# Attention scores computed twice, the second time transposed with the peak in the contraction, in a vision kernel on one core

## The chip, the cores and the metric

The kernel runs on one core of one Trainium2 chip, in one launch. The time is the device time of one execution in microseconds (us). The engines are TensorE (PE, with its weight loads PEld), VectorE (DVE), ScalarE (ACT), GpSimd (POOL) and SyncE (SP, which here issues DMAs).

## The reference, cut to what matters

64 images of 3 x 256 x 256 pass three parts, all in float32. `edge` is a gray image and two Scharr filters, `attn` is an RWKV6 layer (mixes, four heads of 32, a scan with decay, a group norm and a gate), and the last part, which the change is about, picks 128 of 256 rows (`idx` of the largest gates, capacity 0.5) and does attention on them with 16 heads of 16:

```python
q = (attn_in @ Wq).reshape(B, C, H, dh)
k = (attn_in @ Wk).reshape(B, C, H, dh)
v = (attn_in @ Wv).reshape(B, C, H, dh)
scores = jnp.einsum('bqhd,bkhd->bhqk', q, k) / jnp.sqrt(jnp.float32(dh))
attn = jax.nn.softmax(scores, axis=-1)
o = jnp.einsum('bhqk,bkhd->bqhd', attn, v).reshape(B, C, D) @ Wo
```

The kernel takes T = 256 rows an image, C is 128 here.

## The kernel before

A unit is two images (IMG), so there are 32 units. Four streams of work exist: FRONT (gray, edges, layer norm), MIX (the mixes and projections), SCAN (the RWKV scan) and DEPTH (the attention on picked rows). `STEP` (L205) is one written order of all stages. Every engine walks through it and runs the stages in which it has a part, each for the unit that is `lag` steps back (L244, `SHIFT` at L236). So in one step each of the stages is run once, for up to six different units, and every engine works strictly in that order. `run_steps` (L254) writes out the first and last steps and loops over the rest, two steps a turn.

PSUM is one ring of eight banks. Each stage that fills banks takes the next ones in the order of `STEP` (`FILLS`, L219); `enter` (L1047) makes PE wait until the earlier user of a bank has been drained. `Slots.filled` and `Slots.drained` are what other engines wait for.

Attention in DEPTH, for the eight groups n of four heads of a unit: `score` (PE, L1259) multiplies q by k with a contraction of 32 rows of which 16 belong to the head (`q_par` holds q for even or odd heads and zeros in the other rows). Two groups, in two of the four groups of 32 rows of the array, alternate. `score` on DVE (L991) takes the row maxima (`peak`), `under_peak` on ACT (L761) writes peak minus score to E in SBUF, a head at a time, `turn` on PE (L1273, by the helper at L1067) transposes E into a bank, ACT takes exp of minus that (L773) into AT, with keys in the partitions, and `value` (L1246) multiplies AT by v and a column of ones. DVE divides (L1002).

Around it: `low_stage` (L1086) makes the low-rank input of the mixes; its second matmul has 32 output rows, for the gate. `level` (L1141) is the scan in seven levels, level 5 has output rows in two of the four strips of 32. On SP (L430) the constants are loaded first, then x of the first unit; `gray_stage` (L436) copies windows of rows of the gray image to other partitions, 10 DMAs an image, and then loads the next unit's x. The filters of PE (`edge`, L1056) read the windows. `keep` (L618) copies h into the buffer that the stage `scatter` had written out.

Of the kernel before, what the change touches and what calls it, by code (L numbers as in the profile page):

```python
# [26 lines left out]
P = 128  # L27
T = 256
D = 256
# [134 lines left out]
def window_moves():  # L164
# [32 lines left out]
D_TURN = lambda n: ("turn", n)  # L197
# [8 lines left out]
    (SCAN, "diag"), (DEPTH, "turn0"), (DEPTH, "turn1"), (SCAN, "norm"), (FRONT, "norm2"), (SCAN, "level0"), (DEPTH, "score2"), (SCAN, "totals"),  # L206
    (SCAN, "norm2"), (DEPTH, "under2"), (SCAN, "near0"), (DEPTH, "under3"), (DEPTH, "score3"), (SCAN, "near1"), (DEPTH, "value0"), (SCAN, "level1"),
    (MIX, "v"), (SCAN, "logit"), (SCAN, "near2"), (DEPTH, "turn2"), (DEPTH, "turn3"), (SCAN, "level2"), (MIX, "g0"), (DEPTH, "value1"),
    (SCAN, "level3"), (DEPTH, "key"), (DEPTH, "o_turn"), (FRONT, "turn"), (DEPTH, "y"), (DEPTH, "rank"), (SCAN, "near3"), (MIX, "shift"),
    (DEPTH, "gate"), (SCAN, "level4"), (DEPTH, "slot"), (DEPTH, "scatter"), (SCAN, "near4"), (MIX, "g1"), (MIX, "low"), (SCAN, "level5"),  # L210
    (DEPTH, "pick"), (SCAN, "near"), (MIX, "mus0"), (SCAN, "level6"), (MIX, "add0"), (SCAN, "keep"), (DEPTH, "select"), (MIX, "mus1"),
    (FRONT, "edge0"), (MIX, "add1"), (SCAN, "level7"), (FRONT, "edge1"), (SCAN, "av0"), (SCAN, "av1"), (SCAN, "gnorm0"), (FRONT, "gray"),
    (DEPTH, "q"), (MIX, "add4"), (FRONT, "norm"), (DEPTH, "k"), (MIX, "r"), (MIX, "w1"), (SCAN, "gnorm1"), (MIX, "mus4"), (SCAN, "o_turn"),
    (SCAN, "spread"), (DEPTH, "score0"), (MIX, "k"), (DEPTH, "under0"), (DEPTH, "score1"), (DEPTH, "under1"), (SCAN, "out"), (DEPTH, "v"),
    (MIX, "w2"),
# [15 lines left out]
FILLS |= {(DEPTH, f"score{m}"): [D_SCORE(n) for n in (2 * m, 2 * m + 1)] for m in range(PAIRS)}  # L231
FILLS |= {(DEPTH, f"turn{m}"): [D_TURN(n) for n in (2 * m, 2 * m + 1)] for m in range(PAIRS)}
# [44 lines left out]
def build(nc, a, units):  # L277
    with ExitStack() as ctx:
# [10 lines left out]
        earlier = sb("earlier", [P, 2, T])  # L289
        slot_no = sb("slot_no", [P, 1])  # L290
        head_of = sb("head_of", [P, NH])
        parity = sb("parity", [P, 2])
        band = sb("band", [WIN, 2, BLK])
        w_x0 = sb("w_x0", [P, FC, NMIX * R])
        w_x2 = sb("w_x2", [P, D])
# [1083 lines left out]
```

## Time and profile before

| | |
|---|---|
| median of 3 runs | 2237.73 us (2236.85 to 2237.82) |
| profiled execution: its time, its span | 2238.2 us, 2236.4 us |
| busy, PE, DVE, ACT, POOL | 91%, 71%, 66%, 48% of the span |
| weight loads | 62% of the span |
| mean granted clock of TensorE | 0.977 |
| matmul records | 31104 |
| DMA, all queues | 128.55 MB, mean 57 GB/s |

The engines overlap, so their shares do not add up. A float32 matmul is two records of PE, one with its load each; a transpose is one. In the 40 slices of the page PE is at 0, 5, 7 and 8 tenths in the first four, at nine tenths or more from the 5th to the 38th, and at 8 and 7 in the last two.

### The profile page before, as it was taken

The page shows a single profiled execution, that of the slowest core. Times are in us where ns is not written, and L with a number is a line of the kernel's source. Part 1 is how long each engine was busy: PE and PEld are TensorE (multiplying, and loading weights), DVE is VectorE, ACT ScalarE, POOL GpSimd, SP SyncE. Part 2 cuts the span into 40 slices and gives each one's busy share as a digit, 9 for nine tenths or more (in the row PEclk, how much of TensorE's full clock was granted, in tenths as well). Part 3 has the DMA queues.
Part 4 walks back from the last instruction along what each step waited for, and adds up shares of the span by engine and source line. Part 5 has one row for each costly group of instructions (what it writes and reads, how often), then busy time and mean ns, then how long its engine had stood idle before and what let it go on. Part 6 is the DMA issues. An engine that isn't in the chain of part 4 may idle for free.

```text
span 2236.4 us, 78318 instructions
## 1 busy us (share of the span) xinstructions
PE 2034.3 (91%) x31104; PEld 1385.3 (62%) x31104; DVE 1584.6 (71%) x2949; ACT 1481.2 (66%) x3233; POOL 1073.0 (48%) x1072
## 2 busy tenths in 40 slices
PE   0578999999999999999999999999999999999987
PEld 0145666666666766666666666666666666666665
DVE  0267777777777767777777777877677787777762
ACT  0356667677666777666667766766776677676664
POOL 1366544555454455555445545445554444554320
PEclk9799999999999999999999999999999999999998
DMA  4222222221122221112222111222212122210000
GB/s 125 75 68 58 63 70 69 61 69 39 55 59 68 69 61 59 43 56 63 70 69 61 49 52 54 65 70 65 66 33 60 58 69 69 61 41 11 11 12 20
DMA packets 128901, 128.55 MB, mean 57 GB/s; under 512 B 9052, under 2 KB 127516, under 8 KB 128540
## 3 DMA queue, kind: packets, MB, share of 16 engines
q1 hardware_dynamic: 128540, 123.34, 18.5%
q8 instruction: 276, 4.52, 0.8%
q14 instruction: 85, 0.70, 0.1%
HBM read 53.44 MB, written 16.78 MB: 31 GB/s over the span
## 4 chain that ended last, share of the span: by engine, by line
PE 74%; issue 7%; ACT 5%; POOL 3%; DVE 3%; DVEq 0%; ACTq 0%; POOLq 0%
PE ring_psum L1083 14%; PE ring_psum L1071 8%; PE ring_psum L1169 5%; PE ring_psum L1063 5%; PE ring_psum L1268 5%; PE ring_psum L1200 4%; PE ring_psum L1235 4%; PE ring_psum L1255 4%; ACT E L769 3%; PE ring_psum L1102 3%; PE ring_psum L1295 3%; PE ring_psum L1286 3%; PE ring_psum L1226 3%; PE ring_psum L1154 3%; PE ring_psum L1183 3%
## 5 line engine op out<-in xcount | busy, mean ns | idle before, releaser
L526 POOL TENSOR_TENSOR mixed<-mixed,xT 128x512 f32<-128x512 f32 x320 | 433.1, 1386 | 347.1 <-DVE mixed L873 347.1
L873 DVE SCALAR_TENSOR_TENSOR mixed<-ring_psum,vecs,delta 128x512 f32<-128x512 f32 x320 | 218.9, 741 | 85.3 <-PE ring_psum L1102 85.0
L769 ACT ACTIVATE E<-ring_psum,peak 128x128 f32<-128x128 f32 x1024 | 270.5, 409 | 4.7 <-DVE peak L999 4.6
L906 DVE TENSOR_TENSOR r_heads<-r_heads,totals 128x1024 f32<-128x1024 f32 x192 | 261.6, 1363 | 0.0
L518 POOL TENSOR_TENSOR delta<-xT 128x1024 f32<-128x1024 f32 x32 | 60.7, 1898 | 335.8 <-ACT xT L576 335.8
L1063 PE MATMUL ring_psum<-window,band 102*32 102x512 f32 x1024 | 127.0, 616 | 66.3 <-DMA window<-gray 66.3
L999 DVE TENSOR_REDUCE peak<-ring_psum 128x4 f32<-128x512 f32 x256 | 159.9, 674 | 15.7 <-PE ring_psum L1268 15.7
L1169 PE MATMUL ring_psum<-r_heads,rk 128*32 128x64 f32 x5632 | 157.1, 232 | 10.0 <-DVE r_heads L906 7.4
L904 DVE TENSOR_TENSOR rk<-rk,totals 128x256 f32<-128x256 f32 x192 | 121.4, 632 | 61.0 <-PE ring_psum L1169 57.3
L836 DVE TENSOR_TENSOR h<-xn,h 128x512 f32<-128x512 f32 x64 | 92.5, 1445 | 95.0 <-ACT xn L576 95.0
L1169 PEld LDWEIGHTS ring_psum<-r_heads,rk 128*32 128x32 f32 x5632 | 118.0, 112 | 52.4 <-issue 40.5
L548 POOL TENSOR_TENSOR near<-near_ident,diag 128x512 f32<-128x512 f32 x32 | 33.6, 1051 | 241.8 <-ACT diag L576 241.8
L1071 PE MATMUL ring_psum<-ident,E 128*128 128x128 f32 x1024 | 139.9, 290 | 8.2 <-ACT E L769 8.1
L576 ACT ACTIVATE AT<-ring_psum 128x512 f32<-128x512 f32 x256 | 137.9, 667 | 10.2 <-PE ring_psum L1071 10.1
L592 ACT ACTIVATE xn<-h,rstd 128x256 f32<-128x256 f32 x256 | 131.8, 600 | 17.1 <-POOL rstd L486 16.2
L665 ACT ACTIVATE g_silu<-ring_psum 128x512 f32<-128x512 f32 x64 | 38.2, 598 | 150.0 <-PE ring_psum L1083 150.0
L1071 PEld LDWEIGHTS ring_psum<-ident,E 128*128 128x128 f32 x1024 | 122.0, 149 | 18.1 <-ACT E L769 11.6
L1268 PEld LDWEIGHTS ring_psum<-kT,q_par 32*128 32x128 f32 x2048 | 112.4, 189 | 32.9 <-issue 30.5
L1268 PE MATMUL ring_psum<-kT,q_par 32*128 32x128 f32 x2048 | 130.3, 286 | 0.8 <-ACT kT L576 0.8
L1255 PE MATMUL ring_psum<-vA,AT 128*32 128x17 f32 x8192 | 95.4, 187 | 34.6 <-issue 31.7
L1255 PEld LDWEIGHTS ring_psum<-vA,AT 128*32 128x32 f32 x8192 | 84.9, 111 | 66.2 <-issue 49.5
L1083 PE MATMUL ring_psum<-mixed,w_x 128*128 128x512 f32 (+1 forms) x256 | 121.3, 605 | 4.8 <-DVE mixed L861 4.8
(136 smaller groups left out, 4814.0 us busy)
## 6 DMA issues: line engine op xcount, KB each, us to landing
x_in<-in_x SPq DMA_DIRECT2D x192, 256.0 KB, 4.6
window<-gray SPq DMA_DIRECT2D x256, 102.0 KB
window<-gray SPq DMA_DIRECT2D x256, 99.0 KB
out_h<-h SPq DMA_DIRECT2D x64, 256.0 KB, 2.2
window<-gray SPq DMA_DIRECT2D x128, 3.0 KB
earlier<-in_earlier SPq DMA_DIRECT2D x1, 256.0 KB
w_v<-in_w_v SPq DMA_DIRECT2D x1, 256.0 KB
w_g<-in_w_g SPq DMA_DIRECT2D x1, 256.0 KB
```

The source lines that it names most:

```text
L526: g.tensor_tensor(m, m, sel(u, xT)[:, f, :, 1:T + 1], ALU.add).then_inc(mixed_ready.sem, 1)
L576: s.activation(out, slots.bank(u, k)[:] if src is None else src, func, **kw).then_inc(slots.drain(u, k), 1)
L769: last = s.activation(E[n % 4][:, hh], depth.bank(u, k)[:, hh * C:(hh + 1) * C], ACT.Identity, scale=-1.0, bias=peak[:, n, hh:hh + 1])
L873: w.scalar_tensor_tensor(mixed[i % (NMIX - 1)][:, f], mix.bank(u, k)[:], x_bias(i, f), delta[:, f], ALU.add, ALU.mult).then_inc(mix.drain( ...
L906: w.tensor_tensor(r_right, r_right, view(t, at, [[0, NH], [2, blocks], [0, H]]), ALU.mult).then_inc(decayed.sem, 1)
L999: w.tensor_reduce(peak[:, n], scores, AX.X, ALU.max).then_inc(peak_ready.sem, 1)
L1063: last = mm(out[b * BLK:(b + 1) * BLK, :], band[:, o], window[:, r * per_tile + b].rearrange("p i d -> p (i d)"), start=True, stop=True)
L1071: last = nc.tensor.transpose(out[:, n * P:(n + 1) * P], tile(n), ident[:])
L1083: last = mm(out[0:rows, :], weights(f), x[:, f], start=f == 0, stop=f == FC - 1)
L1169: last = mm(out[b * width:b * width + BLK, j * cols:(j + 1) * cols], rk_u[:, 1, at:at + BLK], right, start=True, stop=True)
L1255: last = mm(out[q, cols], AT[:, 4 * g + hh, q], vA[:, img * HF + head], start=True, stop=True)
L1268: last = mm(out[:, hh * C:(hh + 1) * C], q_par[odd][rows, c, cols], kT[rows, c, cols], start=True, stop=True)
```

## The change

The scores are computed twice. The first time (`score`) they only serve the row maxima, which DVE now writes to `peak`, one column for each head, spread so that a transpose (`top`) puts each head's maxima into an array row in which `q_par` of that head's parity is zero. DVE adds minus these rows to `q_par` (`aug`, function `q_peak`), and `k` is stored twice, with ones in just that row (`kT_par`). `cross` multiplies k by q with the operands exchanged: the result is the transposed score minus the maximum. ACT takes exp of it straight into AT. E, `under_peak` and the transposes of E go. Scores are made for a whole image at once, in four banks and with all four row groups alternating; `value` is cut in two halves.

The gate's low projection is made in four column strips with 256 columns each, and read by ACT with 64 partitions at a time. Level 5 uses four output strips. At the start x is loaded ahead of the constants, every second constant is issued by ACT, and so are the window copies of the second image of the first unit. `STEP` and `SHIFT` are new: the order now begins with the gray image, and depth, mix and scan stages have other lags. With them the loop's first stage is another one, and the largest lag is 3 where it was 4.

```diff
-FILLS |= {(DEPTH, f"score{m}"): [D_SCORE(n) for n in (2 * m, 2 * m + 1)] for m in range(PAIRS)}
-FILLS |= {(DEPTH, f"turn{m}"): [D_TURN(n) for n in (2 * m, 2 * m + 1)] for m in range(PAIRS)}
+FILLS |= {(DEPTH, f"score{img}"): [D_SCORE(QG * img + g) for g in range(QG)] for img in range(IMG)}
+FILLS |= {(DEPTH, f"cross{img}"): [D_CROSS(QG * img + g) for g in range(QG)] for img in range(IMG)}
+FILLS |= {(DEPTH, f"top{img}"): [D_TOP(img)] for img in range(IMG)}
...
+    (FRONT, "gray"), (DEPTH, "aug0"), (MIX, "add4"), (MIX, "k"), (DEPTH, "top0"), (SCAN, "gnorm0"), (DEPTH, "v"), (SCAN, "gnorm1"), (FRONT, "norm"),
+    (MIX, "r"), (SCAN, "o_turn"), (DEPTH, "exp0"), (DEPTH, "exp1"), (DEPTH, "cross0"), (DEPTH, "top1"), (MIX, "w1"), (MIX, "mus4"), (SCAN, "spread"),
+    (DEPTH, "value0"), (DEPTH, "aug1"), (DEPTH, "sum0"), (SCAN, "out"), (MIX, "w2"), (DEPTH, "cross1"), (SCAN, "diag"), (SCAN, "norm"),
+    (DEPTH, "exp2"), (SCAN, "totals"), (SCAN, "level0"), (DEPTH, "exp3"), (SCAN, "near0"), (MIX, "g0"), (DEPTH, "value1"), (SCAN, "level1"),
+    (SCAN, "norm2"), (MIX, "g1"), (FRONT, "norm2"), (DEPTH, "sum1"), (SCAN, "near1"), (SCAN, "level2"), (DEPTH, "o_turn"), (SCAN, "logit"),
+    (FRONT, "turn"), (SCAN, "near2"), (DEPTH, "y"), (SCAN, "level3"), (DEPTH, "key"), (MIX, "v"), (DEPTH, "rank"), (MIX, "shift"), (MIX, "add0"),
+    (SCAN, "near3"), (SCAN, "near4"), (SCAN, "level4"), (DEPTH, "slot"), (DEPTH, "scatter"), (SCAN, "near"), (MIX, "low"), (DEPTH, "pick"),
+    (SCAN, "level5"), (MIX, "add1"), (MIX, "mus0"), (DEPTH, "select"), (DEPTH, "gate"), (MIX, "mus1"), (SCAN, "keep"), (SCAN, "level6"),
+    (DEPTH, "k"), (DEPTH, "peak0"), (DEPTH, "peak1"), (DEPTH, "peak2"), (DEPTH, "q"), (FRONT, "edge0"), (FRONT, "edge1"), (DEPTH, "score0"),
+    (SCAN, "level7"), (DEPTH, "score1"), (SCAN, "av0"), (DEPTH, "peak3"), (SCAN, "av1"),
...
+            load(Unit(None, 0, 0))
+            for dst, name in CONST_LOADS[0::2]:
                 sp.dma_start(dst, a[name]).then_inc(consts, 16)
-            load(Unit(None, 0, 0))
...
+                out = enter(u, mix, M_LOW(1))
+                for f in range(FC):
+                    for b, q in enumerate(STRIPS):
+                        half = slice(b // 2 * N // 2, (b // 2 + 1) * N // 2)
+                        last = mm(out[q, 0:N // 2], w_x0[:, f, P:P + R], xp[:, f, half], start=f == 0, stop=f == FC - 1)
+                last.then_inc(mix.fill(u, M_LOW(1)), 1)
...
-                                last = mm(out[b * width:b * width + BLK, j * cols:(j + 1) * cols], rk_u[:, 1, at:at + BLK], right, start=True, stop=True)
+                                q, n = (slice(b * width, b * width + BLK), j) if lv < MASKED else (STRIPS[2 * b + j % 2], j // 2)
+                                last = mm(out[q, n * cols:(n + 1) * cols], rk_u[:, 1, at:at + BLK], right, start=True, stop=True)
...
             def k_stage(u):
-                copy(u, depth, D_K, kT[:].rearrange("p c s -> p (c s)"))
+                used = [(depth, back(u, 1), D_AV(img)) for img in range(IMG)] if exists(u, 1) else []
+                wait_banks(act, Slots.filled, (depth, u, D_K), *used)
+                for n in range(2):
+                    last = s.activation(kT_par[n][:].rearrange("p c s -> p (c s)"), depth.bank(u, D_K)[:], ACT.Identity,
+                                        scale=peak_row[:, 1, n:n + 1], bias=peak_row[:, 2, n:n + 1])
+                last.then_inc(depth.drain(u, D_K), 1)
 
...
+            act.wait_ge(zeroed, PADS)
+            gray_stage(Unit(None, 0, 0))
+            for dst, name in CONST_LOADS[1::2]:
+                act.dma_start(dst, a[name]).then_inc(consts, 16)
+            act.wait_ge(*gray_ready.done(Unit(None, 0, 0)))
+            fill_window(act, 1)
             act.wait_ge(consts, ALL_CONSTS)
-            act.wait_ge(zeroed, PADS)
...
+            def peaks(pair):
                 def stage(u):
                     for n in (2 * pair, 2 * pair + 1):
-                        k = D_SCORE(n)
-                        if exists(u, 1):
-                            dve.wait_ge(*depth.drained(back(u, 1), k))
-                        dve.wait_ge(*depth.filled(u, k))
-                        scores = depth.bank(u, k)[:].rearrange("p (h k) -> p h k", h=4)
-                        w.tensor_reduce(peak[:, n], scores, AX.X, ALU.max).then_inc(peak_ready.sem, 1)
+                        img, g = divmod(n, QG)
+                        wait_banks(dve, Slots.filled, (depth, u, D_SCORE(n)), *([(depth, back(u, 1), D_TOP(img))] if exists(u, 1) else []))
+                        scores = depth.bank(u, D_SCORE(n))[:].rearrange("p (h k) -> p h k", h=4)
+                        w.tensor_reduce(view(peak, img * FC * P + 2 * DH * g, [[P, FC], [DH, 2]]), scores, AX.X, ALU.max).then_inc(depth.drain(u, D_SCORE(n)), 1)
+                return stage
+
+            def q_peak(img):
+                def stage(u):
+                    k = D_TOP(img)
+                    dve.wait_ge(*depth.filled(u, k))
+                    for n in range(2):
+                        q = q_par[n][:, :, img * C:(img + 1) * C]
+                        last = w.scalar_tensor_tensor(q, depth.bank(u, k)[:, 0:FC * C].rearrange("p (c s) -> p c s", c=FC), peak_row[:, 0, n:n + 1], q, ALU.mult, ALU.add)
+                    last.then_inc(depth.drain(u, k), 1)
                 return stage
 
...
+            def score(img):
+                def stage(u):
+                    groups = range(QG * img, QG * (img + 1))
+                    outs = enter(u, depth, *[D_SCORE(n) for n in groups], needs=[(depth, u, D_Q), (depth, u, D_K)])
+                    for hh in range(4):
+                        c, odd = hh // 2, 1 - hh % 2
+                        for g, out in enumerate(outs):
+                            rows, cols = slice(32 * g, 32 * g + 32), slice(img * C, (img + 1) * C)
+                            last = mm(out[:, hh * C:(hh + 1) * C], q_par[odd][rows, c, cols], kT_par[odd][rows, c, cols], start=True, stop=True)
+                            if hh == 3:
+                                last.then_inc(depth.fill(u, D_SCORE(groups[g])), 1)
+                return stage
+
+            def top(img):
+                def stage(u):
+                    out = enter(u, depth, D_TOP(img), needs=[(depth, u, D_SCORE(QG * img + g)) for g in range(QG)])
+                    for c in range(FC):
+                        last = nc.tensor.transpose(out[:, c * P:(c + 1) * P], peak[:, img, c], ident[:])
+                    last.then_inc(depth.fill(u, D_TOP(img)), 1)
+                return stage
+
+            def cross(img):
+                def stage(u):
+                    groups = range(QG * img, QG * (img + 1))
+                    outs = enter(u, depth, *[D_CROSS(n) for n in groups], needs=[(depth, u, D_TOP(img))])
                     for hh in range(4):
                         c, odd = hh // 2, hh % 2
-                        for n, out in zip(both, outs):
-                            img, g = divmod(n, QG)
+                        for g, out in enumerate(outs):
                             rows, cols = slice(32 * g, 32 * g + 32), slice(img * C, (img + 1) * C)
-                            last = mm(out[:, hh * C:(hh + 1) * C], q_par[odd][rows, c, cols], kT[rows, c, cols], start=True, stop=True)
+                            last = mm(out[:, hh * C:(hh + 1) * C], kT_par[odd][rows, c, cols], q_par[odd][rows, c, cols], start=True, stop=True)
                             if hh == 3:
-                                last.then_inc(depth.fill(u, D_SCORE(n)), 1)
-                return stage
-
-            def turn(pair):
-                def stage(u):
-                    for m in (2 * pair, 2 * pair + 1):
-                        turn4(u, depth, D_TURN(m), lambda hh: E[m % 4][:, hh], needs=[(depth, u, D_SCORE(m))])
+                                last.then_inc(depth.fill(u, D_CROSS(groups[g])), 1)
                 return stage
 
```

## Rows read from the trace of the kernel before

**Rows 1.** The page, part 1: busy us, share of the span, instructions.

```profile
PE 2034.3 (91%) x31104; PEld 1385.3 (62%) x31104; DVE 1584.6 (71%) x2949; ACT 1481.2 (66%) x3233; POOL 1073.0 (48%) x1072
```

**Rows 2.** Stretches, steady part: us, busy us (instructions) of each engine, clock, DMA, GB/s.

```profile
236.42:1937.65 1701.23, 1634.77 (x25280) 1120.98 (x25279) 1288.23 (x2393) 1201.11 (x2628) 866.79 (x858) 0.99 0.20 60
```

**Rows 3.** Waits of PE, 236 to 1937 us: total, times, longest.

```profile
PE ring_psum L1138 <- DVE oT L888: 28.8, 11, 2.7
PE ring_psum L1255 <- issue: 25.2, 22, 1.9
```

**Rows 4.** Chain of waits at a back edge: start, us, what.

```profile
1070.37 3.69 issue
```

**Rows 5.** Stretches, behind that wait.

```profile
1075.14:1078.52 3.38, 3.38 (x52) 3.03 (x56) 1.56 (x9) 1.95 (x4) 2.44 (x5) 0.66 0.25 72
```

**Rows 6.** PE in order of time, steady: start, us, what.

```profile
1002.05 1.16 PE L1268 MATMUL ring_psum<-kT,q_par 32*128 32x128 f32 x16
1003.14 3.72 PE L1200 MATMUL ring_psum<-w_o,oT 128*128 128x256 f32 x16
...
1009.52 1.97 PE L1071 MATMUL ring_psum<-ident,E 128*128 128x128 f32 x16
1011.41 0.69 PE L1169 MATMUL ring_psum<-r_heads,rk 128*32 128x64 f32 x32
1012.04 1.72 PE L1268 MATMUL ring_psum<-kT,q_par 32*128 32x128 f32 x32
1013.69 1.67 PE L1255 MATMUL ring_psum<-vA,AT 128*32 128x17 f32 x128
...
1026.82 0.65 PE L1071 MATMUL ring_psum<-ident,key 128*128 128x128 f32 x4
1027.31 0.60 PE L1071 MATMUL ring_psum<-ident,o_att 128*128 128x128 f32 x4
...
1044.51 1.14 PE L1102 MATMUL ring_psum<-low,w_x 32*128 32x512 f32 x8
1045.59 1.92 PE L1063 MATMUL ring_psum<-window,band 102*32 102x512 f32 x16
```

**Rows 7.** Stretches of L1268 alone: PE busy (x), PEld busy (x), clock, DMA, GB/s.

```profile
1002.45:1002.90 0.45, 0.45 (x12) 0.45 (x12) 1.00 0.08 9
1012.75:1013.05 0.30, 0.30 (x16) 0.30 (x16) 1.00 0.13 41
```

**Rows 8.** PE in order of time, last steps: low projections, level 5.

```profile
2088.05 3.29 PE L1083 MATMUL ring_psum<-mixed,w_x 128*128 128x512 f32 x7
...
2092.57 0.66 PE L1071 MATMUL ring_psum<-ident,slot_of 128*128 128x128 f32 x4
...
2148.39 1.07 PE L1169 MATMUL ring_psum<-r_heads,rk 128*32 128x128 f32 x16
2149.39 0.66 PE L1071 MATMUL ring_psum<-ident,slot_of 128*128 128x128 f32 x4
```

**Rows 9.** Order of time at the start: x, ACT's table load, copies, first matmul.

```profile
12.29 3.67 SPq L434 DMA_DIRECT2D x_in<-in_x  x6
...
21.52 1.28 ACT L582 ACT_TABLE_LOAD   x1 [21.52 <-DMA x_in<-in_x]
...
30.37 20.95 SPq L443 DMA_DIRECT2D window<-gray  x20
...
58.00 5.84 PE L1063 MATMUL ring_psum<-window,band 102*32 102x512 f32 x32 [58.00 <-DMA window<-gray]
```

**Rows 10.** Groups by line: busy us, mean ns; idle before, releaser.

```profile
L769 ACT ACTIVATE E<-ring_psum,peak 128x128 f32<-128x128 f32 x1024 | 270.5, 409 | 4.7 <-DVE peak L999 4.6
L999 DVE TENSOR_REDUCE peak<-ring_psum 128x4 f32<-128x512 f32 x256 | 159.9, 674 | 15.7 <-PE ring_psum L1268 15.7
L836 DVE TENSOR_TENSOR h<-xn,h 128x512 f32<-128x512 f32 x64 | 92.5, 1445 | 95.0 <-ACT xn L576 95.0
L1022 DVE SCALAR_TENSOR_TENSOR h<-ring_psum,gate,h 128x256 f32<-128x256 f32 x128 | 52.9, 476 | 9.3 <-PE ring_psum L1295 9.3
```

More of the change, by code:

```diff
@@ L196 @@
 D_SCORE = lambda n: ("score", n)
-D_TURN = lambda n: ("turn", n)
+D_CROSS = lambda n: ("cross", n)
+D_TOP = lambda img: ("top", img)
 D_AV = lambda img: ("av", img)
@@ L210 @@
[L210 to L213, printed above, removed]
@@ L425, in image, with opens, fill_window @@
             return scaled(u, IMG, img)
+        def opens(u):
+            return u.i is None and u.first == 0
+        def fill_window(eng, img):
+            for b, at, r, row, n in WINDOW_MOVES:
+                first = gray[row:row + 1, img, r, 0:1]
+                taps_of = bass.AP(tensor=first.tensor, offset=first.offset, ap=[[list(gray[:].ap[0])[0], n], [1, 3], [1, D]])
+                eng.dma_start(window[3 * at:3 * (at + n), b, img], taps_of).then_inc(window_ready.sem, 16)
         block = ctx.enter_context(nc.Block())
@@ L1037, in _ @@
             for img in range(IMG):
-                stages[SCAN, f"av{img}"], stages[SCAN, f"gnorm{img}"], stages[DEPTH, f"value{img}"] = av(img), gnorm(img), value(img)
+                stages[SCAN, f"av{img}"], stages[SCAN, f"gnorm{img}"], stages[DEPTH, f"sum{img}"] = av(img), gnorm(img), value(img)
+                stages[DEPTH, f"aug{img}"] = q_peak(img)
             for pair in range(PAIRS):
-                stages[DEPTH, f"score{pair}"] = score(pair)
+                stages[DEPTH, f"peak{pair}"] = peaks(pair)
             run_steps(dve, units, stages)
@@ L1255, in stage @@
                                 last = mm(out[q, cols], AT[:, 4 * g + hh, q], vA[:, img * HF + head], start=True, stop=True)
[L1256 removed]
+                    if part:
+                        last.then_inc(depth.fill(u, k), 1)
                 return stage
[L1259 removed]
+            def score(img):
                 def stage(u):
[L1261 to L1262 removed]
+                    groups = range(QG * img, QG * (img + 1))
[8 more added lines that the diff above has]
+                return stage
@@ L1313, in _ @@
             for img in range(IMG):
-                stages[SCAN, f"av{img}"], stages[DEPTH, f"value{img}"] = av(img), value(img)
-            for pair in range(PAIRS):
-                stages[DEPTH, f"score{pair}"], stages[DEPTH, f"turn{pair}"] = score(pair), turn(pair)
+                stages[SCAN, f"av{img}"], stages[DEPTH, f"score{img}"] = av(img), score(img)
+                stages[DEPTH, f"value{img}"], stages[DEPTH, f"sum{img}"] = value(img, 0), value(img, 1)
+                stages[DEPTH, f"top{img}"], stages[DEPTH, f"cross{img}"] = top(img), cross(img)
             pe.wait_ge(consts, ALL_CONSTS)
```

100 lines of the change are left out of this document (43 added, 57 removed).

## The prediction

> **What bounds the kernel now.** The page's engine line comes first: TensorE (PE) is busy for 91% of the span, VectorE (DVE) for 71%, ScalarE (ACT) for 66% [rows 1]. A share is only an average, so the next view is the table of stretches: between the input loads at 236.42 and 1937.65 us lie 26 steps of 65.43 us, and PE works 1634.77 of 1701.23 us, 62.9 us of each step [rows 2]. Its 2.6 us of idle time a step are in the waits of the same stretch: 28.8 us in 11 waits on DVE's oT (L888), 25.2 us in the value products with no releaser that the profile shows [rows 3]. The chain of waits tells where the 11 come from: at the loop's back edge nothing issues on DVE for 3.69 us ahead of oT [rows 4], PE stands still, and then its granted clock is 0.66 in the next 3.38 us, part of them at the lower of its two levels (1.2 GHz) [rows 5]. So in the steady part a us taken out of PE's row is a us of the step, as long as DVE keeps up. Ahead of it lies a start in which PE has nothing to do until 58.00 us [rows 9].
>
> **The change, part by part.** I take PE's cost of a block from its start to the start of the next block.
>
> Removed from PE in each step: the transposes of E, two runs of 16 at 1.89 (1009.52 to 1011.41), 3.78. The old scores: 16 records take 1.09 (1002.05 to 1003.14), twice, and one block of 32 takes 1.65 (1012.04 to 1013.69), 3.83 [rows 6]. Sum 7.6.
>
> Added: scores and crossed scores, four blocks of 32 records with four groups of 32 rows side by side, where the old blocks have two. The old trace has no such block. Lower end, the columns streamed: the mus block from 1044.51 to 1045.59 has four row groups too and as many columns (8 x 512 = 4096), 1.08. Upper end: the old block of 32 with its groups two by two, 1.65 [rows 6]. Inside it: in the middle of a block of 16 the two-group pattern has 12 matmuls and 12 loads in a stretch of 0.45 us; at the seam of two pairs, where row groups differ, there are 16 and 16 in 0.30 us [rows 7]. So more than two groups do run at once, and their loads too. I take 1.15, near the lower end: 4.6 (4.3 to 6.6). The peaks' transposes are two pairs of records; four in one block cost 0.49 (1026.82 to 1027.31) [rows 6], apart I take 0.6 (0.5 to 1.0). Together 5.2, so this part saves 2.4 us a step (0 to 2.8).
>
> The gate's low projection is 4 of the 8 records of L1083 w_x. These 8 with 16 of L1169 take 4.52 (2088.05 to 2092.57), the 16 alone 1.00 (2148.39 to 2149.39) [rows 8], so 4 take 1.76. They become 16 records of 256 columns in four column strips: 4096 columns, which cost 1.08 in the mus block. Saving 0.68. Level 5, the 16 records of 1.00, goes from two strips to four, with the columns of the levels below it (32 records of 64), which take 0.63 (1011.41 to 1012.04) [rows 6]. Saving 0.37. Together 1.05 (0 to 1.1).
>
> PE's sum: 2.4 + 1.05 = 3.5 us a step (0 to 3.9), 112 over 32. The first two units' steps are set by the gray image and its copies instead, so I count 110.
>
> ACT loses 32 activations of E a step (270.5 us of busy time in all, 8.5 a step) [rows 10] and gains one more copy of k; it is not the bound, so I count nothing. DVE gets four scalar_tensor_tensor of 128x256 out of PSUM, 476 ns each as at L1022 [rows 10]: 1.9 us a step, 49.5 busy us become 51.4 of 62 [rows 2]. On average that is hidden; where it stands, not quite. From the end of score0 DVE has in its order 8 peaks (0.64 each when in pairs), two edge sums (1.45 beside a busy POOL, 0.69 with POOL idle, as the first ones), two sums for o_var (0.68), two corrections of q (0.95 for the pair) and two o_n (0.68): 5.1 + 1.4 to 2.9 + 1.4 + 0.95 + 1.4 = 10.3 to 11.8. Beside it PE has level7 (1.9), score1 (1.15), av (2.8), k (1.9), a top (0.3), v and r (1.8 each), all by neighbouring starts as above: 11.7, and then needs o_n. Also, score0 and score1 hold all eight banks, and v and r enter two of them only when the last peaks are out. I put 0.3 us a step on that (0 to 2).
>
> The order is turned, so that the loop's back edge falls in this very place, behind av1 and ahead of aug0. The 3.69 us of DVE come on top there: o_turn would wait some 3.2 us where now the diagonal waits 2.6. With 0.6 in 13 double steps, the 0.3 of each step, and the clock as low behind it as now: 12 us lost (40 gained to 60 lost, as PE has more or less ahead than I count).
>
> SP's queue: 20 copies of the window take 20.95 us to issue [rows 9], x about 4. Gray is ready some 10 us into the step, so SP is free for the output at 35, which is when PE ends its scatter; keep wants that buffer 8 us later. I count nothing, and 1 us a step if it slips.
>
> **The start.** Now x is issued from 12.29 to 15.96, lands at 21.52, the copies go out on one queue from 30.37 to 51.32 and PE starts at 58.00, 6.7 later [rows 9]. After: x is issued from 0.75 to 4.4 and lands 5.5 later as now, at 9.9; gray takes 8.8 as now and is ready at 18.7, 11.7 earlier. ACT issues its 12 constants at 0.47 from 14.2 to 19.8, then 10 copies at 1.05 to 30.3, SP its 10 until 29.2. PE starts at 37.0, 21 us earlier. If two queues do no more than one, 11.7 remain. The memsets on which ACT now waits end at 6.9 plus 0.5 for peak, under x.
>
> **The sum** is made on the profiled execution, span 2236.4: 2236.4 - 110 - 21 + 12 = 2117. For the last unit PE is not the bound, but its chain of peak, turn, correction, cross and exp is as long as the old one from score to value, so no more comes off there. The run took 1.8 us more than its span (2238.2), the median of the runs 0.5 less than that run: 2119.
>
> **A rule against it.** The block of 16 passes 16 loads of 32x128 in 1.09 us [rows 6]. The Trainium skill (TensorE: Matmul & The Clock Gate, LDWEIGHTS) has a load's time go by its columns and not its rows, 107 ns for 128 columns, so a load for a quarter of the rows is no cheaper. Were all loads one behind the other, a block would be 32 x 107 = 3.4 us; the 1.09 for 16 excludes that much. A milder form is the first rival.
>
> **Rivals.**
> 1. Loads queue, and four groups are no faster than two: blocks of 1.65, 2.0 us a step more than forecast, 64 in all: 2183. For it: loads fill nearly the whole of the old block. Against: the seam of [rows 7].
> 2. DVE sets the step around the peaks: behind score1 PE waits for banks and for o_n in every step, 2 us in 28 steps: 2119 + 56 = 2175. For it: the two sums above lie within 1.5 us of each other. Against: PE's is the longer one when POOL is idle.
> 3. Slower than before: the same place, with its whole chain from peak over top and aug to cross exposed while scores hold all eight banks. It ends above 2237.7 from a wait of (2238 - 2119) / 28 = 4.3 us in each step on; at 5 us the time is 2259. For it: the chain goes from PE to DVE and back twice in one step. Against: beside each link stand 1 to 4 us of other work of PE.
> 4. The strips save nothing, as four small matmuls cost their switch of tiles again: +1.05 a step: 2153.
>
> **Chances.** Forecast (2095 to 2145) 0.52, rival 1 0.13, rival 2 0.22, rival 4 0.08, rival 3 0.04, no difference 0.01. The range holds the forecast's, rivals 2 and 4, and stops short of 1 and 3: 2090 to 2178. What a measurement can tell from no change is 0.2%, 4.5 us: faster 0.95, same 0.01, slower 0.04.
>
> **What would show it.** PE's first matmul near 37 us; 62.2 us between x loads; score and cross blocks of 32 records at 1.1 to 1.2; the gate's low projection at 1.1 in strips; in 13 places a PE wait of about 3 us for o_n (L943) in place of oT (L888); ACT's share under 60%. I am wrong if these blocks take 1.65, or if PE's idle time rises from 2.6 to over 4.6 us a step.

## The result, and the profile after

The changed kernel takes 2214.66 us, the median of 4 runs (2213.76 to 2216.55); the kernel before takes 2237.71 in the same session (2236.85 to 2237.82). The ratio is 0.9905, 95% interval 0.988 to 0.993: faster by 1%, where the forecast had 5.3% and a range of 2090 to 2178. The direction was right; the time lies 96 us above the forecast and 37 above the range. In the later sessions the kernel before had medians of 2234.4 to 2238.0, and each experiment is given as a ratio to the runs of its own session; differences in us between experiments of different sessions carry these few us with them.

The page of the kernel after: its span line, part 1, which answers [rows 1], and one group of part 5 (busy us, mean ns; idle before, releaser), which answers L999 of [rows 10]:

```profile
span 2213.3 us, 81145 instructions
PE 1952.9 (88%) x32640; PEld 1293.4 (58%) x32640; DVE 1607.7 (73%) x3077; ACT 1254.8 (57%) x2305; POOL 1062.4 (48%) x1073
...
L1010 DVE TENSOR_REDUCE peak<-ring_psum 128x4 f32<-128x512 f32 x256 | 161.6, 684 | 118.5 <-PE ring_psum L1302 118.5
```

PE lost 81 us of busy time, and the span only 23. Where the rest went is told by the stretches: the steady part between the same two input loads, answering [rows 2], and three short stretches at a back edge of the loop (the jump from the end of a turn of two steps to its start), answering [rows 5] (us, busy us and instructions of PE, PEld, DVE, ACT, POOL; granted clock, DMA share, GB/s):

```profile
1166.00:1170.18 4.18, 0.01 (x3) 0.01 (x1) 1.52 (x3) 3.52 (x4) 3.98 (x5) 0.87 0.04 6
1170.18:1173.95 3.77, 3.77 (x5) 1.60 (x6) 0.00 (x0) 0.00 (x0) 3.69 (x2) 0.50 0.02 7
1173.95:1176.94 2.99, 2.99 (x12) 2.53 (x11) 2.52 (x6) 0.60 (x1) 0.14 (x1) 0.67 0.14 40
...
222.79:1917.74 1694.95, 1561.51 (x26511) 1038.28 (x26509) 1299.63 (x2496) 1017.02 (x1871) 857.39 (x858) 0.98 0.20 60
```

The last line is 26 steps of 65.19 us, 0.24 less than before. PE's busy time went from 62.88 to 60.06 us a step, and its idle time rose from 2.55 to 5.13. So nearly all that was taken out of PE's row came back as standing still. The first three lines show one piece of that: 4.18 us in which PE runs nothing, 3.77 us at a granted clock of 0.50, all of it at 1.2 GHz, and 2.99 us at 0.67, partly so. Before, the clock behind the back edge was 0.66 for 3.38 us [rows 5].

The waits of PE in the steady part of after, 222 to 1918 us (us in total, times, longest), which answer [rows 3]; behind the arrow stands what ended the wait, its releaser, and "issue" means that the profile shows none:

```profile
PE ring_psum L1105 <- issue: 49.6, 12, 4.3
PE ring_psum L1093 <- DVE o_att L1032: 20.2, 26, 0.8
PE ring_psum L1093 <- DVE key L983: 17.7, 25, 0.8
PE ring_psum L1289 <- issue: 16.1, 14, 1.4
PE ring_psum L1211 <- issue: 12.7, 14, 1.3
PE ring_psum L1197 <- DVE r_heads L919: 10.0, 25, 0.5
PE ring_psum L1213 <- issue: 5.5, 12, 0.8
```

Together these are 131.8 of the 133.4 us of idle time. The forecast wait for DVE's o_n (L943) is not among them. The largest has no releaser: 12 times, 4.1 us each, ahead of L1105, the first projection behind the value products of the scan (`av`). The chain of waits of after shows where this is, first in a step without a back edge, then in one with it (start, us, what):

```profile
1103.22 1.91 PE ring_psum L1105 x4
1105.13 0.22 PE ring_psum L1311 x2
1105.35 1.73 PE ring_psum L1271 x8
...
1166.01 4.17 issue
1170.18 3.78 PE ring_psum L1105 x4
1173.95 0.43 PE ring_psum L1311 x2
1174.38 2.55 PE ring_psum L1271 x8
```

The same three blocks take 3.86 us there and 6.76 here, and 4.17 us of nothing stand ahead of them: 7.1 us at this back edge. It is one of the dearer ones. Start to start the three blocks take 3.77 us without a back edge, 6.6 to 6.7 behind five of the twelve and 5.3 to 5.5 behind the other seven, 2.1 more on average; with the 4.1 of standing that makes 6.3 us a back edge. Before, it was the wait of 2.6 us on oT and some 1.5 us of low clock: 4.1.

What PE does in the 4.17 us stands in the view of the loop's own line (L275 in after, L270 in before, both `with eng.Fori(0, turns) as i:`; duration in ns: least, median, most). First after, then before:

```profile
L275 PEldq COMPARE_BRANCH  x13: 83/4228/4392, 381.0 to 1953.5; - x13
L270 PEldq COMPARE_BRANCH  x12: 83/3640/3882, 413.1 to 1859.9; - x12
```

The blocks themselves came out as forecast. PE of after in order of time (start, us, line, tiles, records), answering [rows 6] and [rows 8]:

```profile
1094.64 1.17 PE L1302 MATMUL ring_psum<-kT_par,q_par 32*128 32x128 f32 x32
1095.74 1.98 PE L1181 MATMUL ring_psum<-r_heads,rk 128*128 128x512 f32 x4
...
1109.60 1.17 PE L1323 MATMUL ring_psum<-q_par,kT_par 32*128 32x128 f32 x32
1110.71 0.44 PE L1311 MATMUL ring_psum<-ident,peak 128*128 128x128 f32 x2
1111.07 1.08 PE L1141 MATMUL ring_psum<-mixed,w_w 128*64 128x256 f32 x8
...
1143.58 1.07 PE L1115 MATMUL ring_psum<-mixed,w_x 128*32 128x256 f32 x16
1144.58 0.66 PE L1093 MATMUL ring_psum<-ident,slot_of 128*128 128x128 f32 x4
1145.16 0.64 PE L1197 MATMUL ring_psum<-r_heads,rk 128*32 128x128 f32 x16
1145.74 1.14 PE L1129 MATMUL ring_psum<-low,w_x 32*128 32x512 f32 x8
```

From start to start, scores and cross take 1.10 and 1.11, a top 0.22 to 0.36, the gate's low projection 1.00, level 5 0.58.

The start of after, in order of time, answering [rows 9]:

```profile
0.76 3.00 SPq L450 DMA_DIRECT2D x_in<-in_x  x6
...
8.01 1.28 ACT L597 ACT_TABLE_LOAD   x1 [8.01 <-DMA x_in<-in_x]
...
16.85 14.33 SPq L441 DMA_DIRECT2D window<-gray  x10
...
16.85 17.14 ACTq L441 DMA_DIRECT2D window<-gray  x10
...
43.59 6.57 PE L1085 MATMUL ring_psum<-window,band 102*32 102x512 f32 x32 [43.59 <-DMA window<-gray]
```

PE starts 14.4 us earlier than before, where 21 were forecast: the copies begin 13.5 us earlier, but ten on each of two queues take 14.3 and 17.1 us to issue, where twenty on one took 20.95, and they land 12.4 and 9.6 us after the last issue of the two queues, where it was 6.7.

### The profile page after: what moved, and what is told of

Read it like the earlier page. It is cut to its first block, busy times and chain, and to the rows that moved or that the text cites. A ratio compares the mean times of both kernels' runs of the same rounds, so it can differ in the third digit from the quotient of the medians.

```text
span 2213.3 us, 81145 instructions
## 1 busy us (share of the span) xinstructions
PE 1952.9 (88%) x32640; PEld 1293.4 (58%) x32640; DVE 1607.7 (73%) x3077; ACT 1254.8 (57%) x2305; POOL 1062.4 (48%) x1073
## 4 chain that ended last, share of the span: by engine, by line
PE 70%; issue 9%; DVE 8%; ACT 5%; POOL 5%; DMA 1%; SPq 1%; ACTq 1%; DVEq 0%; POOLq 0%
PE ring_psum L1105 9%; PE ring_psum L1228 6%; PE ring_psum L1085 5%; PE ring_psum L1263 5%; PE ring_psum L1156 5%; PE ring_psum L1129 4%; PE ring_psum L1302 3%; PE ring_psum L1093 3%; PE ring_psum L1211 3%; PE ring_psum L1181 3%; PE ring_psum L1254 3%; PE ring_psum L1344 3%; PE ring_psum L1271 3%; PE ring_psum L1289 2%; PE ring_psum L1323 2%
## 5 line engine op out<-in xcount | busy, mean ns | idle before, releaser
L539 POOL TENSOR_TENSOR mixed<-mixed,xT 128x512 f32<-128x512 f32 x320 | 404.9, 1299 | 597.8 <-DVE mixed L886 597.8
L1010 DVE TENSOR_REDUCE peak<-ring_psum 128x4 f32<-128x512 f32 x256 | 161.6, 684 | 118.5 <-PE ring_psum L1302 118.5
L1289 PEld LDWEIGHTS ring_psum<-vA,AT 128*32 128x32 f32 x8192 | 88.7, 110 | 96.3 <-issue 92.5
L1197 PE MATMUL ring_psum<-r_heads,rk 128*32 128x64 f32 x5632 | 128.9, 228 | 15.4 <-DVE r_heads L919 14.4
L591 ACT ACTIVATE AT<-ring_psum 128x512 f32<-128x512 f32 x256 | 132.2, 603 | 14.4 <-PE ring_psum L1323 13.9
L1105 PE MATMUL ring_psum<-mixed,w_g 128*128 128x512 f32 x256 | 128.6, 625 | 0.0
L1019 DVE SCALAR_TENSOR_TENSOR q_par<-ring_psum,peak_row,q_par 128x256 f32<-128x256 f32 x128 | 55.7, 477 | 96.2 <-PE ring_psum L1311 96.1
L1105 PE MATMUL ring_psum<-mixed,w_k 128*128 128x512 f32 x128 | 81.2, 767 | 49.6 <-issue 49.6
L1228 PE MATMUL ring_psum<-w_o,oT 128*128 128x256 f32 x512 | 123.2, 395 | 1.5 <-DVE oT L963 1.5
L1289 PE MATMUL ring_psum<-vA,AT 128*32 128x17 f32 x8192 | 101.1, 187 | 24.0 <-issue 19.6
L1156 PE MATMUL ring_psum<-w_v,mixed 128*128 128x256 f32 x512 | 117.4, 383 | 0.0
L591 ACT ACTIVATE v<-ring_psum 128x512 f32<-128x512 f32 x64 | 38.2, 598 | 136.1 <-PE ring_psum L1156 136.1
L1211 PE MATMUL ring_psum<-v,A 128*32 128x64 f32 x4096 | 94.2, 220 | 16.4 <-issue 15.3
L1228 PEld LDWEIGHTS ring_psum<-w_o,oT 128*128 128x128 f32 x512 | 98.0, 196 | 16.3 <-DVE oT L963 2.3
L572 POOL TENSOR_TENSOR o_var<-o_var,minus_half 128x8 f32<-128x8 f32 x64 | 105.0, 1641 | 5.0
```

What stands on the lines that cost most here:

```text
L539: g.tensor_tensor(m, m, sel(u, xT)[:, f, :, 1:T + 1], ALU.add).then_inc(mixed_ready.sem, 1)
L591: s.activation(out, slots.bank(u, k)[:] if src is None else src, func, **kw).then_inc(slots.drain(u, k), 1)
L1010: w.tensor_reduce(view(peak, img * FC * P + 2 * DH * g, [[P, FC], [DH, 2]]), scores, AX.X, ALU.max).then_inc(depth.drain(u, D_SCORE(n)), 1)
L1105: last = mm(out[0:rows, :], weights(f), x[:, f], start=f == 0, stop=f == FC - 1)
L1156: last = mm(out[:, jj * D:(jj + 1) * D], x[:, f, j * P:(j + 1) * P], w_v[:, f], start=f == 0, stop=f == FC - 1)
L1197: last = mm(out[q, n * cols:(n + 1) * cols], rk_u[:, 1, at:at + BLK], right, start=True, stop=True)
```

## The experiments

Theory A was: PE's own instruction supply stands for some 4 us at the loop's back edge; before, this was covered by long matmuls and by the wait for DVE; now it falls behind the many tiny matmuls of `av`, where nothing covers it. The rivals to it were DVE's peaks (rival 2) and the waits for o_att and key. Kernel 1 below is the kernel of experiment 1.

**1. The loop cut elsewhere.** The order of after is the same sequence, but the loop's turn begins at the peaks, behind the projections k, which are long matmuls.

```diff
+CUT = STEP.index((DEPTH, "peak0"))
+SHIFT = {**SHIFT, **{stage: SHIFT.get(stage, 0) + 1 for stage in STEP[CUT:]}}
+STEP = STEP[CUT:] + STEP[:CUT]
```

> The changed kernel with the same order of stages, but the step begins at peak0 (behind select, mus1, level6 and k), so the loop's back edge stands behind long matmuls of PE, and where DVE waits for scores anyway. Theory A (PE's own fetch at the back edge is exposed behind the small matmuls of av, 4.1 us of idle time and 2.8 us of low clock, 12 times): the wait of 4.1 us goes, 60 to 84 us come off, 2130 to 2155 us. Theory B (the double steps are long because DVE and its chain are late, wherever the cut is): less than 15 us come off.

Measured: 2142.28 us, ratio 0.9572 (0.9539 to 0.9605). The waits of PE, 222 to 1918 us:

```profile
PE ring_psum L1218 <- issue: 30.4, 26, 1.5
PE ring_psum L1098 <- DVE o_att L1037: 21.9, 28, 0.8
PE ring_psum L1098 <- DVE key L988: 18.8, 27, 0.8
PE ring_psum L1268 <- issue: 13.9, 12, 1.4
...
PE ring_psum L1294 <- issue: 5.7, 10, 0.7
```

The waits of 4.1 us are gone, the steady clock is 1.00, and 72 us came from three lines that move no instruction within the sequence: only where the sequence is cut. (The two empty places by which the bank order is filled up move with the cut; experiments 2 and 11 leave them where they are.) The waits for o_att and key stay. L1268 with 12 waits of 1.2 us is what is left of the back edge. All waits without a releaser are 50.4 us here (one more of 0.4). The branch is still as long as before:

```profile
L280 PEldq COMPARE_BRANCH  x13: 83/3710/4083, 365.7 to 1873.7; - x13
```

The one that starts at 1119.3 lasts until 1122.9; PE has the long matmuls of k queued, works until 1122.1 and begins again at 1123.1.

**2. After without a loop.** All steps are written out.

```diff
-    turns = max(0, (units - start) // 2 - 1)
+    turns = 0
```

> The changed kernel with all steps written out, no loop. Theory A: no back edge, so the double steps of 63.2 and 68.1 us become two of 63.2: 2150 us or below; every other wait of PE (o_att, key, the short issue stalls) stays as it is. Theory B: the step stays at 65.2 us on average, 2205 to 2215 us.

Measured: 2118.59 us, ratio 0.947 (0.9437 to 0.9504), steps of 61.7 us, and no branch in PE's sequencer. The loop of after costs 96 us in all: twelve back edges of 6.3 are 75, and the waits ahead of L1289, which fell from 16.1 to 1.7 us, are 14 more. That this is the forecast's time to half a us is chance: the forecast had 56 us of back edges in it.

**3. Before without a loop**, the same edit.

> The kernel before with all steps written out. Theory A: its back edge costs 2.6 us and 1.5 us at the low clock, 11 or 12 times: about 2190 us, and the changed kernel written out is then 35 to 60 us faster than this one. Theory B: within 10 us of 2238.

Measured: 2225.55 us (10 runs, 2215.79 to 2231.57), ratio 0.9952 (0.9929 to 0.9975); 2190 was missed by 35 us. The waits of PE, 236 to 1937 us, show it:

```profile
PE ring_psum L1255 <- issue: 19.9, 16, 4.0
PE ring_psum L1169 <- issue: 16.9, 8, 3.3
PE ring_psum L1183 <- issue: 7.5, 7, 1.4
PE ring_psum L1071 <- issue: 7.0, 4, 2.9
```

The wait for oT is gone, but waits without a releaser of up to 4 us appear where the looped kernel had none above 1.9 [rows 3]. Some come back every sixth step (the four ahead of L1071 at 574, 963, 1356 and 1747 us), so they go by the place in the written-out program and not by the stage alone. Why the written-out kernel before has them and the written-out kernel after has not is open. Without loops the change is worth 107 us (2225.6 less 2118.6), with them 23.

**4. After with the start of before.** Constants first, one queue, no copies by ACT.

```diff
-            return u.i is None and u.first == 0
+            return False
...
+            for dst, name in CONST_LOADS:
+                sp.dma_start(dst, a[name]).then_inc(consts, 16)
             load(Unit(None, 0, 0))
-            for dst, name in CONST_LOADS[0::2]:
-                sp.dma_start(dst, a[name]).then_inc(consts, 16)
...
```

> The changed kernel with the start of the kernel before: constants first, x behind them, all window copies on SP. PE's first matmul comes at 58 us and not at 43.6: the time is 14 us longer, 2229 us, if the start's gain is kept to the end (theory A). A rival: the first steps absorb it, as they are set by gray and copies, and it is under 5 us.

Measured: 2222.53 us (2214.97 to 2225.24), ratio 0.9931 (0.9902 to 0.9959). PE starts at 55.72, 12.1 later than in after, and the median is 7.9 us above that of after in its own session. The new start is worth some 8 us at the end, not 14; this kernel's runs spread over 10 us, so the 8 are rough.

**5. Before cut in the same kind of place.** The order of before, its turn beginning at `gnorm0`, which puts `av` last ahead of the back edge.

```diff
+CUT = STEP.index((SCAN, "gnorm0"))
+SHIFT = {**SHIFT, **{stage: SHIFT.get(stage, 0) + 1 for stage in STEP[CUT:]}}
+STEP = STEP[CUT:] + STEP[:CUT]
```

> The kernel before, unchanged but for the place of the loop's back edge: the step begins at gnorm0, so that PE meets the back edge behind the 192 short records of av (as in the changed kernel) and not behind out, v and w2. Theory A (what counts is how much work stands in PE's queue when its sequencer reaches the back edge): PE waits some 4 us there 11 or 12 times without a releaser, then runs 2.8 us longer at the low clock; against the 4.1 us of now that is +35 us, 2260 to 2280 us. Theory B (the back edge hurts only in the changed order, through DVE): 2238 us within 8.

Measured: 2264.23 us, ratio 1.0115 (1.0091 to 1.014). The chain of waits of this kernel at a back edge:

```profile
1069.58 0.11 PE ring_psum L1190 x6
1069.70 4.57 issue
```

The old kernel, with nothing changed but the cut, becomes 28 us slower and shows the wait of after: 11 waits of 4.2 us in the steady part where it had 11 of 2.6 on oT. Its branch lasts 4.18 us in the median. The expectation's 35 us counted the 2.8 us of low clock for each back edge, which is too much for most of them.

**6. The key later.** In 6 to 9 the base is kernel 1. `key` is moved behind the mixes' v. The rank stage is split: DVE's part (`earlier`) stays behind `key`, PE's comes later, behind `scatter`. Of `scatter`, PE's and SP's part goes ahead of PE's rank, and DVE's (`add_out`) stays behind `slot`. The gate's second half (`g1`) goes ahead of the scan's norm.

```diff
-    (SCAN, "norm2"), (MIX, "g1"), (FRONT, "norm2"), ...
-    ... (SCAN, "level3"), (DEPTH, "key"), (MIX, "v"), (DEPTH, "rank"), (MIX, "shift"), (MIX, "add0"),
-    (SCAN, "near3"), (SCAN, "near4"), (SCAN, "level4"), (DEPTH, "slot"), (DEPTH, "scatter"), (SCAN, "near"), ...
+    (MIX, "g1"), (SCAN, "norm2"), (FRONT, "norm2"), ...
+    ... (SCAN, "level3"), (MIX, "v"), (DEPTH, "key"), (DEPTH, "earlier"), (MIX, "shift"), (MIX, "add0"),
+    (SCAN, "near3"), (SCAN, "near4"), (SCAN, "level4"), (DEPTH, "scatter"), (DEPTH, "rank"), (DEPTH, "slot"), (DEPTH, "add_out"), (SCAN, "near"), ...
```

> The changed kernel with the back edge ahead of peak0 as in the earlier run (2142 us) and in the order of stages: g1 ahead of the scan's norm2, PE's key behind v, PE's scatter between key and rank. Theory: PE's waits for key (0.7 us a step) and most of that for o_att (0.8) come from an order that leaves 13 us of PE's work between out and key for a chain of 15 us; with 3.5 us of v ahead of key the first is gone: 20 to 35 us less, 2107 to 2122. Rival: the same time comes back as another wait of the chain (rank, level4 or slot), 2135 to 2150.

Measured: 2228.38 us (10 runs), ratio 0.9963 (0.9943 to 0.9984): 86 slower than kernel 1 where a gain was expected. The waits of PE say why:

```profile
PE ring_psum L1098 <- ACT xn L612: 44.6, 26, 1.9
```

The wait for key is gone, and one for ACT's xn of 1.7 us a step has come: the norms moved too; one for `near` of 0.6 us a step is also new. Two moves were in one run, so this settles nothing on the key.

**7. Kernel 1 with the groups of scores and cross two by two**, as in the kernel before.

```diff
-                    for hh in range(4):
-                        c, odd = hh // 2, 1 - hh % 2
-                        for g, out in enumerate(outs):
+                    for hh, g in [(hh, 2 * m + gg) for m in range(2) for hh in range(4) for gg in range(2)]:
+                        c, odd, out = hh // 2, 1 - hh % 2, outs[g]
```

> The changed kernel with the back edge ahead of peak0, and in score and cross the groups two by two as before (first two row groups for all four heads, then the other two). If four row groups at once are what makes a block take 1.10 us, a block takes 1.65 us again, 2.2 us a step: 2142 + 70 = 2212 us. Rival: PE has 2 to 3 us of waits in a step that take it in, under 30 us more.

Measured: 2188.09 us, ratio 0.9782 (0.9759 to 0.9806), 46 over kernel 1. One block in order of time:

```profile
1087.08 1.72 PE L1307 MATMUL ring_psum<-kT_par,q_par 32*128 32x128 f32 x32
1088.73 1.98 PE L1186 MATMUL ring_psum<-r_heads,rk 128*128 128x512 f32 x4
```

The same 32 matmul records and 32 loads take 1.65 us with two row groups and 1.10 with four. That is 2.2 us a step of work, 70 in 32 steps, but the kernel lost only 46: its waits without a releaser fell from 50.4 to 37.3 us in the steady part.

**8. Kernel 1 with the gate's low projection and level 5 as before.** The cut shows the projection; level 5 and what ACT reads of both go back in the same way.

```diff
-                    for b, q in enumerate(STRIPS):
-                        half = slice(b // 2 * N // 2, (b // 2 + 1) * N // 2)
-                        last = mm(out[q, 0:N // 2], w_x0[:, f, P:P + R], xp[:, f, half], start=f == 0, stop=f == FC - 1)
+                project(u, M_LOW(1), lambda f: w_x0[:, f, P:P + R], xp, R)
```

> The changed kernel with the back edge ahead of peak0, and with the gate's low projection and level 5 as in the kernel before. By PE's blocks that is 0.7 and 0.4 us a step more: 2142 + 35 = 2177 us. Rival: waits take it in, under 12 us.

Measured: 2153.19 us, ratio 0.9619 (0.9591 to 0.9647), 11 over kernel 1, where 35 were expected for 1.05 us of PE's work a step. The waits without a releaser are 28.4 us in six lines, against 50.4 in kernel 1; the two largest:

```profile
PE ring_psum L1259 <- issue: 10.5, 12, 1.2
PE ring_psum L1207 <- issue: 8.6, 13, 0.9
```

So experiments 7 and 8, read backwards: of the 70 us of PE's work that four row groups save, 46 arrive, and 13 of the other 24 are such waits; of the 34 that the strips save (1.05 in 32 steps), 11 arrive, and the other 23 are matched by 22 us of such waits. What these waits are for is not shown.

**9. Kernel 1, the key alone.** As 6, but the norms stay and `near3` goes ahead of `key`.

```diff
-    (FRONT, "turn"), (SCAN, "near2"), (DEPTH, "y"), (SCAN, "level3"), (DEPTH, "key"), (MIX, "v"), (DEPTH, "rank"), (MIX, "shift"), (MIX, "add0"),
-    (SCAN, "near3"), (SCAN, "near4"), (SCAN, "level4"), (DEPTH, "slot"), (DEPTH, "scatter"), (SCAN, "near"), ...
+    (FRONT, "turn"), (SCAN, "near2"), (DEPTH, "y"), (SCAN, "level3"), (MIX, "v"), (SCAN, "near3"), (DEPTH, "key"), (DEPTH, "earlier"), (MIX, "shift"), (MIX, "add0"),
+    (SCAN, "near4"), (SCAN, "level4"), (DEPTH, "scatter"), (DEPTH, "rank"), (DEPTH, "slot"), (DEPTH, "add_out"), (SCAN, "near"), ...
```

> The changed kernel with the back edge ahead of peak0 (2142 us) and PE's key behind v, the scatter between key and rank, near3 ahead of key; the norms stay where the change has them. The earlier reordering lost 1.7 us a step at the turn of xn, since ACT's norms stood behind g1, and 0.6 at near. Theory: with the norms left alone that is gone, and so is PE's wait for key (18.8 us in 26 steps): 2115 to 2130 us. Rival: the chain norm, logit, key, rank, shift, low is one chain that sets the step whatever stands beside it, so the time is 2142 or more, with the wait moved to low or rank.

Measured: 2151.85 us, ratio 0.963 (0.9594 to 0.9665). The first waits of PE, 222 to 1918 us:

```profile
PE ring_psum L1098 <- DVE o_att L1037: 21.5, 27, 0.8
PE ring_psum L1294 <- issue: 16.8, 13, 1.5
```

The 18.8 us for key are gone and the step is 62.8 us as in kernel 1. The waits without a releaser are 54.1 us (50.4 in kernel 1), 4 of those 19. Most of the rest is in PE's busy time: in 26 steps it is 1545.1 us against 1532.0, with the same matmuls; why they take longer is open. The 10 us by which this kernel's median is the longer one are not in the steps: 8 of them lie behind the last x load (294.8 us to the end, 286.7 in kernel 1).

**10. The order of 9 without a loop** (the edit of 2, made on after and not on kernel 1).

> The same order with all steps written out, against 2118.6 us for the changed kernel written out. Theory: 15 to 25 us less, about 2098 us. Rival: 2118 or more.

Measured: 2111.93 us, ratio 0.9465 (0.9429 to 0.95). The best kernel of the study, 6.7 below kernel 2, where 15 to 25 were expected. The interval is that of kernel 2's almost to the digit, so that the key's move is worth anything is not shown. The step is 61.7 us in both; the profiled runs differ behind the last x load (279.8 us to the end for 289.3).

**11. After with four steps a turn**, so 5 back edges instead of 12.

```diff
-    turns = max(0, (units - start) // 2 - 1)
+    turns = max(0, (units - start) // 4 - 1)
-            step(i, 2, start)
-            step(i, 2, start + 1)
-    for s in range(start + 2 * turns if turns else min(start, last), last):
+            for j in range(4):
+                step(i, 4, start + j)
+    for s in range(start + 4 * turns if turns else min(start, last), last):
```

> The changed kernel with four steps in a turn of the loop in place of two, the back edge in the same place in the order: 6 turns in place of 13, so 5 back edges in place of 12. If each costs 7 us (4.1 of idle time, 2.8 at the low clock), 49 us come off: 2166 us. Written out it took 2118.6, with 12 back edges 2214.7, so a cost that goes by the number of back edges gives 2158 between the two. Rival: something other than the number of back edges made the difference (code in a loop as such), and it stays above 2195.

Measured: 2171.92 us, ratio 0.9727 (0.969 to 0.9763). The first wait of PE, 222 to 1918 us:

```profile
PE ring_psum L1105 <- issue: 24.1, 5, 5.0
```

Seven back edges less are 42.7 us less, 6.1 each; with the 6.3 us of above it would be 44, with the expectation's 7 it is 49. From one `out` (L1228) to the next every fourth step is 68.4 to 69.2 us long, the others 61.4 to 63.9. The five back edges that are left stand longer than those of after, 4.8 us on average for 4.1, and PE's branch lasts 5.0 in the median; why is open.

**12. After with the first unit's copies all on SP.**

```diff
-                for img in range(1 if opens(u) else IMG):
+                for img in range(IMG):
...
-            act.wait_ge(*gray_ready.done(Unit(None, 0, 0)))
-            fill_window(act, 1)
```

> The changed kernel with all 20 window copies of the first unit on SP, x still ahead of the constants. Forecast of the prediction: two queues bring PE's start from 46.3 to 37. In the trace the two queues took 14.3 and 12.9 us for ten copies each and the landing 12.4 us more, PE began at 43.6. Theory: what two queues gain in issue they lose in the engines' queues beside x, so with one queue PE begins at 44 to 47 us, and the time is 2215 within 3. Rival: 10 us later, 2225 us.

Measured: 2219.74 us (2208.65 to 2223.36), ratio 0.9928 (0.9895 to 0.9961), an interval that holds after's own ratio. The start in order of time:

```profile
17.98 18.93 SPq L441 DMA_DIRECT2D window<-gray  x20
...
42.78 5.46 PE L1083 MATMUL ring_psum<-window,band 102*32 102x512 f32 x32 [42.78 <-DMA window<-gray]
```

With one queue PE starts at 42.78, with two at 43.59: the second queue gained nothing. (The 12.9 us of the expectation for ACT's ten copies are 17.1 in the trace of after.)

## Why the prediction was right and wrong

**PE's work: right.** The blocks of four groups were forecast at 1.15 and take 1.10; the upper end of 1.65 is what two groups take (experiment 7), so the reading of the seam in [rows 7] held and rival 1 fell. The gate is 1.00 for 1.08, level 5 0.58 for 0.63, the tops a little under 0.6. PE's busy time fell by 2.8 us a step and not by 3.5; some 0.5 of the difference is the lower clock (half of PE's busy time in the stretches at 1.2 GHz is 29.5 us in the 26 steps, 16.8 before). ACT is at 57%, as forecast. Rival 4 fell with the strips' 1.00 us, though experiment 8 shows that at the end they are worth 11 us and not 35. Rival 3 fell too: the kernel is not slower.

**The back edge: a step that failed.** The forecast read the 3.69 us without an instruction on DVE [rows 4] as the whole of the loop's cost, and put a wait for o_n of 3.2 us and 1.5 of slow clock in its place, "the clock as low behind it as now". PE's own branch it put at nothing. In PE's waits the profile of before does not show that branch, since long matmuls covered it and PE then stood for oT; but the view of the loop's line shows it, 3.6 us in the median, and the forecast had no term for it. In after PE has only the tiny matmuls of `av` queued, its branch lasts 4.2 us, PE stands 4.1, and the three blocks behind it cost 2.1 us more on average at the lower clock: 6.3 for 4.7. DVE stands at the same time (0 us busy in the stretch from 1170.18), but PE does not wait for it. Experiments 1, 2, 5 and 11 show this from four sides: another cut of the same order takes 72 us off, no loop 96, a cut in the same kind of place makes the old kernel 28 slower, and a back edge less is 6.1 us less. Why a taken branch lasts so long on PE's sequencer (the other engines' records of it last under 0.1 us, though DVE's next record at L275 stands 3.1 us behind) is not shown; theory A's instruction supply is a guess at it. Against the forecast, which had 4.7 in it for each, the back edges explain 19 of the 96 us. As a choice in the change they are the largest item: 72 us for where the loop is cut.

**Waits not counted: the other step that failed, and the larger in the account.** The forecast let every us taken out of PE's row come off the step "as long as DVE keeps up", and put no wait on the chain to o_att and key. PE waits for these two 1.5 us a step, 38 us in the steady part. The forecast followed DVE from the scores to o_n, and not the depth chain from `out` over w2, the norm on ACT and POOL, g_silu and DVE's r_sum to o_att and key. The forecast's 0.3 us a step for DVE at the peaks (and the 2 us of rival 2) did not come: PE does not wait for o_n or for banks there, while DVE itself waits 118.5 us for the scores, 3.7 a step, ahead of L1010, where it waited 15.7 before [rows 10]. Taking the wait for key away did not shorten the step (experiment 9), so the 38 us are what PE stood there, and not shown to be what the kernel would gain.

**Other waits without a releaser.** Outside the back edge they rose from 28.9 us (25.2 of it in one line [rows 3]) to 34.3. Those ahead of L1289, L1211 and L1213 come 14, 14 and 12 times in 26 steps, about once in a turn of two steps (L1289 at 985.1, 1115.7, 1248.5 and 1380.2 us), so they too go by the place in the program. Experiments 7 and 8 show that such waits are longer in total when PE has less work; their cause is not shown.

**The start: a term mis-sized.** x first works as forecast (table load at 8.01, gray ready at 16.85), but the copies cost 1.4 to 1.7 us each on two queues beside each other, not 1.05, and they land later behind their issue. 14.4 for 21; 8 of it reach the end (experiment 4).

**The account of the 96 us**: against the forecast step of 62.2 us, 26 steps of 65.19 are 78 us more. By busy time that is 18 (60.06 for 59.38, 13 of it the lower clock), by idle time 59: 21 more than before at the back edges, 38 for o_att and key, 5 each for r_heads and for other waits without a releaser, less the wait for E that is gone (3) and the 8 that the forecast had given DVE. The start is 7. (The 21 and the 13 count from the kernel before, which has 11 back edges in its 26 steps where after has 12; the 19 above count from the forecast's 4.7 for each.) The last 11 lie in the first steps and the tail, and no run settled them. The forecast's own sum was also 5 short: 0.6 in 13 places and 0.3 in 32 steps are 17 us, and it put 12; and 13 turns have 12 back edges, not 13.

The forecast's own sign of being wrong, idle time over 4.6 us a step, was met: 5.13.

## What to carry to other kernels

Ask the profile for the loop's own line before the loop is moved: it gives each engine's branch, also where other work hides it, and the list of waits does not. Then look at what each engine has queued ahead of the back edge. A sequence can be cut anywhere, so try the cut behind long matmuls, or write the steps out; here three lines that rotate the order were worth three times what the change gained with its own cut. Writing out is not free of such waits: the kernel before gained only 12 us by it. When work is taken from the engine that sets the step, recheck the chains beside it. Here the order was new as well, so which of the two uncovered the waits for o_att and key is not shown.

## What the runs showed of the hardware

A taken branch at the loop's end lasted 3.3 to 4.7 us on PE's sequencer with two steps a turn and 5.0 in the median with four; one that was not taken, 0.08. Behind tiny matmuls PE issued nothing for 3.8 to 4.6 us (5.0 at most with four steps a turn). At the back edge shown, the next 3.8 us ran at 1.2 GHz and the 3.0 behind them partly so; behind a cut that follows long matmuls only 1.2 us of standing were left and no stretch at the lower clock. 32 matmul records of 32x128 with their loads take 1.10 us in four row groups and 1.65 in two. With two DMA queues that issued ten copies each (14.3 and 17.1 us side by side) PE started no earlier than with one that issued twenty (18.9 us): 43.59 and 42.78. Written out without a loop, the kernel before shows standing of up to 4.0 us in places where the looped one has none above 1.9, the kernel after none above 1.6.
